# Scores moved in the first attention, puts moved in the sort, graph layers joined in one block each

### Which function is being tuned?

```python
x = layernorm(x)                      # with the layers around it
# layer 0: attention over each source node's edges
h = x @ W.T
alpha = leaky_relu(al[row] + ar[col]) # scores: two products of the rows
alpha = exp(alpha) * node_vec[col]
out = segment_sum(alpha * h[col], row) / segment_sum(alpha, row)
# layer 1: two gated convolutions, each
h = relu(fc1(x) + segment_sum(w * x[src], dst) @ conv + fc2(x) * fc3(x))
# layer 3: three mean layers, each
h = x @ Ws.T + segment_mean(x[src], dst) @ Wn.T + b
```

### What was edited?

Four edits. In the first attention the scores stand ahead of the products with the node vector in TensorE's stream. In the sort the rows of block b are put by six steps later, not three, and the last six puts follow the first two placing steps. The two convolutions share one block, and so do the three mean layers: one set of tiles, own semaphores for each layer, and between two layers every engine drains, raises `over` and waits until all five have. At each stage's end its semaphores are cleared at once and all engines meet at one more barrier; before, the clearing was put off by a stage.

```diff
-        k.turns.stage_over(nc, sems)
+        nc.clear_and_free_semaphores(sems)
+        nc.all_engine_barrier()
...
             def counting(b, s, turn):
                 beside(load_x, 0, False)(b, s, turn)
                 beside(store_x, 3, False)(b, s, turn)
-                if b >= 3:
-                    put_rows_by(b - 3)
+                if b >= 6:
+                    put_rows_by(b - 6)
 
             def placing(b, s, turn):
                 two_slots(load_keys)(b, s, turn)
-                take_rows_back(b, s, turn)
+                if b >= 4:
+                    take_rows_back(b, s, turn)
                 beside(load_x, 0, True)(b, s, turn)
                 beside(store_x, 3, True)(b, s, turn)
 
             all_blocks(EDGE_BLOCKS, counting, 4)
-            for b in range(EDGE_BLOCKS - 3, EDGE_BLOCKS):
+            for b in range(2):
+                placing(b, b, 0)
+            for b in range(EDGE_BLOCKS - 6, EDGE_BLOCKS):
                 put_rows_by(b)
-            for q in range(4):
-                sp.wait_ge(put_by[q], 16 * len(range(q, EDGE_BLOCKS, 4)))
-            all_blocks(EDGE_BLOCKS, placing, 4)
+            for b in range(4):
+                sp.wait_ge(put_by[b], 16 * len(range(b, EDGE_BLOCKS, 4)))
+                take_rows_back(b, b, 0)
+            for b in range(2, EDGE_BLOCKS):
+                placing(b, b % 4, b // 4)
...
+            def scores(b, s, turn):
+                pe.wait_ge(x_ready, b + 1)
+                if later(b, 1):
+                    pe.wait_ge(leaky_done, b)
+                pe.matmul(p_z[:, :], k.W["attLW"], xs[:, s % 2, :], start=True, stop=False)
+                pe.matmul(p_z[:, :], k.W["attRW"], xd[:, s % 2, :], start=False, stop=True).then_inc(z_done, 1)
+
             def products(b, s, turn):
                 if later(b, 1):
                     pe.wait_ge(asum_done, b)
...
                 ins.then_inc(nv_done, 1)
-                pe.wait_ge(x_ready, b + 1)
-                if later(b, 1):
-                    pe.wait_ge(leaky_done, b)
-                pe.matmul(p_z[:, :], k.W["attLW"], xs[:, s % 2, :], start=True, stop=False)
-                pe.matmul(p_z[:, :], k.W["attRW"], xd[:, s % 2, :], start=False, stop=True).then_inc(z_done, 1)
...
-            edge_steps([(2, turn_out), (0, turn_rows), (0, products)])
+            edge_steps([(2, turn_out), (0, turn_rows), (0, scores), (0, products)])
...
+        over = [sem(f"over{i}") for i in range(len(each) - 1)]
+        programs = [layer(k, tiles, sem, i, *e) for i, e in enumerate(each)]
         block = nc.Block()
         block.__enter__()
 
         @block.gpsimd
         def _(pool):
+            for i, layer_of in enumerate(programs):
+                if i >= 1:
+                    pool.wait_ge(over[i - 1], 5)
+                layer_of.on_pool(pool)
+                if i < len(over):
+                    pool.drain().then_inc(over[i], 1)
...
-        layer(nc, k, "conv1", k.x1, False, False, False, k.W["conv1"], ("gated", 1), k.x1, None, pair0)
-        layer(nc, k, "conv2", pair0, True, True, False, k.W["conv2"], ("gated", 2), pair0, None, k.apart)
+        layers(nc, k, "conv",
+               (k.x1, False, False, False, k.W["conv1"], ("gated", 1), k.x1, None, pair0),
+               (pair0, True, True, False, k.W["conv2"], ("gated", 2), pair0, None, k.apart))
...
-        k.turns.stage_over(nc, [])
-        nc.all_engine_barrier()
```

More of the change, by code:

```diff
@@ L51, with phase @@
     pass
[L54 to L73, removed]
 @contextmanager
-def phase(nc, k, title):
+def phase(nc, title):
     with ExitStack() as ctx:
@@ L88, in sem @@
         def sem(name):
[L89 removed]
+            sems.append(nc.alloc_semaphore(f"{title}_{name}"))
             return sems[-1]
         yield sb, ps, sem
[L93 removed]
+        nc.clear_and_free_semaphores(sems)
+        nc.all_engine_barrier()
 def run_blocks(eng, blocks, body, unroll=2):
@@ L150, in setup @@
     R = len(k.vec_names)
-    with phase(nc, k, "setup") as (sb, ps, sem):
+    with phase(nc, "setup") as (sb, ps, sem):
         rc = sb("rc", [P, 2, P], I32)
@@ L314, in sort_edges @@
     BOTH = range(2)
-    with phase(nc, k, "sort") as (sb, ps, sem):
+    with phase(nc, "sort") as (sb, ps, sem):
         def pair(name, shape, dt=F32):
@@ L692, in sorted_lists @@
     BOTH = range(2)
-    with phase(nc, k, "lists") as (sb, ps, sem):
+    with phase(nc, "lists") as (sb, ps, sem):
         def pair(name, shape):
@@ L847, in attend_layer0 @@
 def attend_layer0(nc, k, x):
-    with phase(nc, k, "layer0") as (sb, ps, sem):
+    with phase(nc, "layer0") as (sb, ps, sem):
         def ring(name, slots=2):
@@ L1098, in weave, with layer @@
                     f(b, b % 4, b // 4)
-def layer(nc, k, title, source, paired, relu, mean, weight, node, a_table, residual, pair):
+def layer(k, tiles, sem_of, number, source, paired, relu, mean, weight, node, a_table, residual, pair):
     gated = node[0] == "gated"
     W = 2 * D if paired else D
[L1109 to L1135, removed]
@@ new lines, in layer, with sem @@
+    rows, hs, same, scale, y, a, h, bb, ut, yo = (
+        tiles.rows[:, :, 0:TB * W], tiles.hs, tiles.same, tiles.scale, tiles.y, tiles.a[:, :, 0:TB * W], tiles.h, tiles.bb, tiles.ut, tiles.yo)
+    gate, prod, ot, total, p_x, p_y, p_t, p_o, p_m = (
+        tiles.gate, tiles.prod, tiles.ot, tiles.total, tiles.p_x, tiles.p_y, tiles.p_t, tiles.p_o, tiles.p_m)
+    def sem(name):
+        return sem_of(f"{name}_{number}")
+    rows_in = [sem(f"rows_in{s}") for s in range(RING)]
+    sent, lines_in, a_in, b_in, stored = ([sem(f"{n}{s}") for s in range(4)]
+                                          for n in ("sent", "lines_in", "a_in", "b_in", "stored"))
@@ new lines, in layer @@
+    rows_used, e_turned, msg_done, total_done, e_multiplied, y_ready = (
+        sem(n) for n in ("rows_used", "e_turned", "msg_done", "total_done", "e_multiplied", "y_ready"))
+    h_done, turned, ut_ready, m0_done, gates_done, gate_ready, prod_done, ot_done, turned_out, yo_ready = (
+        sem(n) for n in ("h_done", "turned", "ut_ready", "m0_done", "gates_done", "gate_ready", "prod_done", "ot_done", "turned_out", "yo_ready"))
+    LINES = 16 if mean else 32
+    apart = isinstance(pair, tuple)
@@ new lines, in layer, with on_pool, gather, scatter @@
+    rows_free = rows_used if paired else e_turned
+    a_free = h_done if paired else turned
+    ends, at_ends = (pair[1], k.at_end[1]) if apart else (pair.rearrange("r (h c) -> (r h) c", h=2), k.at_pair)
+    def on_pool(pool):
+        def gather(b):
+            if b >= RING:
+                pool.wait_ge(rows_free, b - RING + 1)
+            pool.nop(nofuse=True)
+            for j in range(TB):
+                t = b * TB + j
+                pool.indirect_dma_start(out=rows[:, b % RING, j * W:(j + 1) * W], out_offset=None, in_=source[0:NPAD, :],
+                                        in_offset=bass.IndirectOffsetOnAxis(ap=k.at_other[1][:, t:t + 1], axis=0)).then_inc(rows_in[b % RING], 16)
+        def scatter(b):
+            pool.wait_ge(y_ready, b + 1)
+            pool.nop(nofuse=True)
+            for j in range(TB):
+                t = b * TB + j
+                pool.indirect_dma_start(out=ends[:, :], out_offset=bass.IndirectOffsetOnAxis(ap=at_ends[:, t:t + 1], axis=0),
+                                        in_=y[:, b % 4, j * D:(j + 1) * D], in_offset=None).then_inc(sent[b % 4], 16)
+        for b in range(AHEAD):
+            gather(b)
+        for b in range(EDGE_BLOCKS):
+            scatter(b)
+            if b + AHEAD < EDGE_BLOCKS:
+                gather(b + AHEAD)
+        for s in range(4):
+            pool.wait_ge(sent[s], 16 * TB * len(range(s, EDGE_BLOCKS, 4)))
@@ new lines, in on_sp, with load_lines, load_a, load_b @@
+    def on_sp(sp):
+        def load_lines(b, s, turn):
+            if later(b, 4):
+                sp.wait_ge(total_done, b - 3)
+            cols = bass.ds(b * BLK, BLK)
+            sp.dma_start(same[:, s, :], as_row(k.same_dram[1][cols]).to_broadcast([P, BLK])).then_inc(lines_in[s], 16)
+            if not mean:
+                sp.dma_start(scale[:, s, :], as_row(k.weight_dram[cols]).to_broadcast([P, BLK])).then_inc(lines_in[s], 16)
+        def load_a(n, q, turn):
+            if later(n, 4):
+                sp.wait_ge(a_free, n - 3)
+            sp.dma_start(a[:, q % 4, :].rearrange("p (j c) -> p j c", j=TB), block_rows(a_table, n)).then_inc(a_in[q % 4], 16)
+        def load_b(n, q, turn):
+            if later(n, 4):
+                sp.wait_ge(yo_ready, n - 3)
+            sp.dma_start(bb[:, q % 4, :].rearrange("p (j c) -> p j c", j=TB), block_rows(residual, n)).then_inc(b_in[q % 4], 16)
+        def store(n, q, turn):
+            sp.wait_ge(yo_ready, n + 1)
+            sp.dma_start(block_rows(pair[0], n) if apart else block_rows(pair, n)[:, :, 0:D], yo[:, q % 4, :].rearrange("p (j c) -> p j c", j=TB)).then_inc(stored[q % 4], 16)
+        stages = [(0, 0, load_lines), ("n", 0, load_a)]
```

(275 more changed lines are left out.)

108 lines of the change are left out of this document (4 added, 104 removed).

### What did one profiled run look like?

The page is one execution under the profiler, slowest core; times in us unless marked ns, Lnnn a source line. Parts: engine busy times, 40 slices in busy tenths (PEclk is TensorE's granted clock), DMA queues, the critical chain, the costliest instruction groups (busy, mean ns, idle before and its releaser), DMA issues. The chain is left out here.

```text
span 6336.3 us, 85098 instructions
## 1 busy us (share of the span) xinstructions
PE 4354.1 (69%) x18381; PEld 2628.2 (41%) x18381; DVE 4129.0 (65%) x12945; ACT 2956.7 (47%) x6519; POOL 4251.0 (67%) x4626
## 2 busy tenths in 40 slices
PE   4578846665888788555888879999766566655520
PEld 1134424443555455333555544444444344434410
DVE  7799945655544566697887858888622244445568
ACT  2366634444444344476333338888533233322247
POOL 6767745554777777534777756666577777777766
PEclk7599967776999899899999989999888788888975
DMA  6776666663776788798333322323366588878989
GB/s 194 228 185 183 183 177 192 193 196 112 222 209 200 261 278 279 270 371 289 89 89 85 85 62 98 104 99 103 117 181 181 160 272 252 255 258 298 303 287 337
DMA packets 941671, 1257.41 MB, mean 198 GB/s; under 512 B 151661, under 2 KB 532920, under 8 KB 941272
## 3 DMA queue, kind: packets, MB, share of 16 engines
q1 hardware_dynamic: 789796, 992.72, 48.8%
q0 software_dynamic: 122304, 258.33, 13.4%
q10 hardware_dynamic: 29222, 2.38, 0.4%
HBM read 775.81 MB, written 477.69 MB: 198 GB/s over the span
## 5 line engine op out<-in xcount | busy, mean ns | idle before, releaser
L1147 POOL DMA_INDIRECT sage_rows<-pair,at_other x392 | 392.7, 1002 | 142.9 <-issue 139.5
L1246 PE MATMUL sage_p_m<-sage_ut,all_w 128*128 128x512 f32 x588 | 367.2, 711 | 151.4 <-DVE sage_ot L1357 147.3
L1155 POOL DMA_INDIRECT pair<-sage_y,at_pair x392 | 387.9, 990 | 119.4 <-issue 117.9
L1281 ACT ACTIVATE sage_ut<-sage_p_t 128x512 f32<-128x512 f32 x294 | 176.9, 602 | 512.0 <-PE sage_p_t L1232 507.7
L2035 PE MATMUL ffn_p_h<-ffn_xt,Wf 128*128 128x512 f32 x784 | 402.5, 596 | 3.0 <-ACT ffn_xt L2065 3.0
L2043 PE MATMUL ffn_p_f<-ffn_hidden,Wf 128*128 128x512 f32 x784 | 399.8, 592 | 0.0
L1357 DVE TENSOR_SCALAR sage_ot<-sage_p_m,vec 128x512 f32<-128x512 f32 x196 | 146.3, 747 | 338.5 <-PE sage_p_m L1246 335.1
L899 POOL DMA_INDIRECT x<-layer_y,at_end x196 | 191.7, 978 | 251.6 <-ACT layer_y L987 203.8
L2072 ACT ACTIVATE ffn_hidden<-ffn_p_h,vec 128x512 f32<-128x512 f32 x392 | 268.4, 685 | 143.5 <-PE ffn_p_h L2035 143.5
L1345 DVE SCALAR_TENSOR_TENSOR conv_prod<-conv_p_m,vec,conv_gate 128x512 f32<-128x512 f32 x196 | 146.9, 750 | 258.4 <-ACT conv_gate L1287 142.0
L1947 POOL TENSOR_TENSOR ffn_rstd<-ffn_shifted,neg_half 128x4 f32<-128x4 f32 x294 | 297.1, 1010 | 23.1
(11 more groups left out here) (329 smaller groups left out, 14639.3 us busy)
## 6 DMA issues: line engine op xcount, KB each, us to landing
sage_a<-pair SPq DMA_DIRECT2D x196, 512.0 KB, 6.9
pair<-layer_zeros SPq DMA_DIRECT2D x98, 512.0 KB
conv_a<-pair SPq DMA_DIRECT2D x98, 512.0 KB
pair<-sage_yo SPq DMA_DIRECT2D x196, 256.0 KB
sage_same<-same SPq DMA_DIRECT2D x147, 256.0 KB, 6.4
rows_with_vec<-sort_xv SPq DMA_DIRECT2D x97, 264.0 KB
x<-sort_xn SPq DMA_DIRECT2D x98, 256.0 KB
sort_key_row<-keys SPq DMA_DIRECT2D x98, 256.0 KB
```

The lines of the kernel that those rows point to most:

```text
L1147: pool.indirect_dma_start(out=rows[:, b % RING, j * W:(j + 1) * W], out_offset=None, in_=source[0:NPAD, :], in_offset=bass.IndirectOffsetO ...
L1155: pool.indirect_dma_start(out=ends[:, :], out_offset=bass.IndirectOffsetOnAxis(ap=at_ends[:, t:t + 1], axis=0), in_=y[:, b % 4, j * D:(j + ...
L1246: pe.matmul(p_m[0][:, :], k.W[f"fc{node[1]}1"] if gated else node[1], ut[:, q % 4, :], start=True, stop=True).then_inc(m0_done, 1)
```

### How long did it take before?

| | before |
|---|---|
| median of 3 runs | 6339.99 us (6339.12 to 6340.11) |
| profiled execution, its time | 6338.38 us |
| its span | 6336.3 us |
| busy: PE, DVE, ACT, POOL | 69%, 65%, 47%, 67% |
| first attention, 1200 to 1300 us: PE, DVE, ACT, POOL busy | 65, 58, 46, 58 us |
| the same stretch: granted TensorE clock | 0.74 |
| first mean layer, 4700 to 4800 us: POOL busy, clock | 76 us, 0.78 |
| counting in the sort, 100 to 200 us: DVE busy, clock | 88 us, 0.54 |

### What was expected?

With the upper clock, GpSimd was to bound the first attention. Terms: 160 + 27 + 10 - 10 = 187 us less (122 with the lower clock); forecast 6155 us, range 6105 to 6235.

### What happened to the run time?

The kernel now needs 2.4% less time.

The changed kernel takes 6186.36 us (median, 6183.77 to 6187.95) against 6339.56 us; the ratio is 0.9757, with a 95% interval of 0.9745 to 0.977. The profiled execution spans 6186.1 us, 150.2 less than before.

A forecast was written before the change was run, and what follows sets the result against it.

The forecast's parts named there:

- The scores can start 2 us earlier: First attention: scores ahead of the vector products let TensorE start at about 1210, not 1212.05; some 95 us over 48 blocks.
- the forecast's way to a slower time: First attention: scores waiting for ScalarE's copies delay the vector products; with barriers costing 5 us more each, about 6380 us.
- The upper clock stays, once the pause is 3 us: First attention: TensorE's pause shrinks to about 3 us and its upper clock then stays, held somewhat likelier than the lower.
- the forecast's two cases: Whole kernel: 187 us less if TensorE keeps the upper clock, 122 us less with the lower.
- The loop falls under GpSimd's pace, GpSimd bounds, 160 us: First attention: with the upper clock GpSimd bounds; at most 203.8 us of its waiting go, put at 160 us.
- Three borders save 9 us each by joining layers: Mean layers: GpSimd's 11.97 us idle shrinks as no block is left and entered; about 9 us per border, 27 us.
- The sort gains 10 us: Sort: SyncE's 62.9 us wait for fetched rows delays node loads; with VectorE nearly full, 10 us are gained.
- One more barrier at the end of each stage, 10 us: Stage ends: each added barrier costs time, the one at the end showing a 1.1 us wait; about 10 us in all.

### Why the total was near, though two of its terms were not

The main cause of the measured outcome is the move of the scores in the first attention: with that edit alone the kernel takes 6178.9 us instead of 6339.4, and with everything else but that edit 6346.6. TensorE no longer stands still while the scores' inputs lie ready, and a block's round of the loop fell from 13.66 to 10.24 us. The stage went from 702.2 to 544.0 us, 158.2 us less; the whole span lost 150.2 us, so the other stages together took 8 us more. The forecast was 6155 us with a range of 6105 to 6235 (its own terms give 6340 - 187 = 6153); measured were 6186.36. That the total is near rests on one large term, 160 us, whose size was put and not worked out.

**The scores can start 2 us earlier: right.** The forecast took it from the row in which TensorE stood 5.02 us for the running sum, while the turned rows lay ready at 1209.93 us. Before, 1212.05 - 1204.91 = 7.14 us passed from the copy of the third product to TensorE's next start; after, 1201.06 - 1195.99 = 5.07 us. That is 2.07 us of the 3.42 that a block of the loop lost (13.66 to 10.24 us), some 99 us over 48 blocks where 95 were forecast. The running sum was also there when the scores were through, as forecast. The vector products do start later in the round, 1204.28 - 1195.99 = 8.29 us behind the copy and not 7.14, which was the forecast's way to a slower time; but the scores no longer follow them, and the round as a whole got shorter.

**The upper clock stays, once the pause is 3 us: wrong.** The pause did shrink, from 5.02 to 2.95 us, but the granted clock still fell to 0.50 within it and came back only when the scores were nearly done. TensorE's work on the chain nevertheless shrank by 1.35 us (3.42 - 2.07), some 65 us over 48 blocks, because the level now rises before the vector products and the third product, and before the change it rose only within the third product. What the clock was worth shows in two pairs of runs. With the pause filled by five useless matmuls, in the old order, the kernel took 6210.4 us, 129 less than before. In the new order, with a quarter of GpSimd's starts in this stage replaced by reads of SyncE, three such matmuls took it from 6185.8 to 6150.3 us. So order and clock are not two gains to be added: the pause that the new order shortens is also what lowers the clock. The measured gain of 153 us lies between the forecast's two cases, 187 us with the upper clock and 122 with the lower.

The Trainium skill describes this on its page TensorE: Matmul & The Clock Gate, in the section on HAM oscillation: in a matmul loop that waits for a DMA in each round, the wait lets the clock fall, and each round begins at half rate again. The trace agrees for a loop that waits for ScalarE's copies, with 0.50 granted when the scores start and 1.00 when they have ended.

**The loop falls under GpSimd's pace, GpSimd bounds, 160 us: the size near (158.2), the step wrong.** The loop of ScalarE and TensorE takes 10.24 us: ScalarE works without a pause from the copy at 1195.99 to 1201.01 us (1.28 us of that is the load of an activation table), then TensorE from 1201.06 until the next copy at 1206.23. It stayed just above GpSimd's pace, for GpSimd's eight starts take 10.19 us (its gathers at 1189.94 and 1200.13 us, one block apart). With a quarter of these starts taken away the time stayed at 6185.8 us; so the loop, not GpSimd, held the changed kernel. With three useless matmuls in the pause instead, the loop fell to 9.47 us and the time to 6169.8, and GpSimd became the bound: TensorE waited for gathers from about the middle of the stage on. With both edits it took 6150.3 us. That the fit of 160 us is so close is luck: it was put somewhere below the 203.8 us that GpSimd waited, with no pace of GpSimd worked out, and the loop came to rest 0.05 us from that pace by chance.

**Three borders save 9 us each by joining layers: wrong, 0.7 us each.** GpSimd's hole went from 11.97 to 11.31 us. The forecast laid it to leaving and entering a block. The instructions of the border's own line, which the forecast did not look at, name it: GpSimd's drain, before and then after (count, shortest, median, longest ns, first and last start).

```profile
L1376 POOLq DRAIN  x5: 9192/9196/9205, 2080.6 to 6100.0; - x5
```

```profile
L1384 POOLq DRAIN  x3: 9194/9200/9204, 1925.0 to 5421.8; - x3
```

9.2 of the 12 us are that one instruction, and the joined form has it too, since every engine drains before it raises its mark. Only 0.7 us went with leaving and entering the block. Whether a mark without the drain would do was not tried.

**The sort gains 10 us: wrong, it ends 2 us later.** GpSimd's last scatter of the sort starts at 837.88 us and not at 835.87. The wait that the move was to remove, SyncE's for fetched rows, stayed (62.9 to 62.1 us). VectorE's waits for the loads of nodes hardly fell, as its row between 60 and 360 us shows before and then after (total, times, longest): the one long wait only moved, from its end at 320.8 us to 340.3.

```profile
DVE sort_stats L450 <- DMA sort_xv<-in_x: 32.3, 21, 16.5
```

```profile
DVE sort_stats L434 <- DMA sort_xv<-in_x: 31.4, 16, 15.7
```

In the changed kernel the rows of a block are put by in DRAM six steps later and not three, so the first go out only in step six; the fetches, which need a free slot among four, therefore stood still for 18.84 us at the start. The last fetch started at 324.1 us and not at 308.0. VectorE had the places of the first block ready earlier (322.2 and not 329.8 us), but the rows had to come back from DRAM first, at 329.70 + 2.59 = 332.29 us, and so the first scatter started at 333.53 us, where it had started at 330.51. The timeline of the changed kernel shows the hole in GpSimd's fetches, the rows taken back and the first scatter, and the rows for 300 to 360 us (busy us of PE, PEld, DVE, ACT, POOL, the granted clock, the DMA share and GB/s), before and after, show VectorE's work moved ahead and then missing behind:

```profile
73.05 0.94 POOL L645 DMA_INDIRECT sort_with_row<-in_x,at_key  x1 [18.84 <-DMA source_rows<-sort_with_row]
...
329.70 2.59 SPq L392 DMA_DIRECT2D sort_with_row<-source_rows  x4
...
333.53 1.01 POOL L661 DMA_INDIRECT sorted<-sort_with_row,sort_place  x1 [8.51 <-issue]
```

```profile
300.00:330.00 30.00, 11.61 (x39) 5.43 (x38) 12.24 (x57) 8.51 (x29) 6.78 (x8) 0.72 0.47 147
330.00:360.00 30.00, 24.33 (x96) 12.19 (x96) 28.80 (x155) 20.56 (x70) 22.78 (x23) 1.00 0.68 182
```

```profile
300.00:330.00 30.00, 22.46 (x87) 10.88 (x86) 23.90 (x117) 16.84 (x56) 16.41 (x18) 1.00 0.55 165
330.00:360.00 30.00, 13.91 (x49) 7.00 (x49) 18.07 (x96) 12.45 (x42) 20.37 (x21) 0.72 0.66 202
```

**One more barrier at the end of each stage, 10 us: of the right size, and not taken apart.** SyncE waits 6.8 us at ten of them, at most 1.2 us at one. Without the barriers and with the scores moved, the kernel took 6178.9 us against 6186.4; but that run also lacks the joined layers and the new sort, so the 7 us are theirs together.

Of the 187 us forecast, then, 160 came out as 158, and the other 27 (27 + 10 - 10) as 8 us lost. Of these, 2.9 lie ahead of the first attention and 5.2 in the second convolution; what made that one longer is not shown.

### What carries over to other kernels?

Ask of each wait in an engine's stream which other work behind it has its inputs already; a product that waits for a late sum should not stand ahead of one that doesn't, above all where the pause also lowers TensorE's clock. Before joining stages to save a border, look which instruction fills the border: here one drain of GpSimd is 9.2 of 12 us, and joining keeps it. A floor read from one engine's pace is no proof that this engine bounds; relieve it and see.

### What was not expected of the hardware?

GpSimd's drain takes 9.2 us at the borders of these layers (9.19 to 9.21 us in eight of them), while those of VectorE, ScalarE and TensorE's queue there take 0.6 to 1.2 us. In the kernel before it was 6.6 us behind the sort's scatters and 8.9 us behind the second attention's, but 0.5 us behind the lists and 1.1 us behind the node pass, stages in which GpSimd starts no indirect transfers; so the length goes with those transfers, though why is not shown. And useless matmuls can pay: five in each block, 4.46 us of TensorE time in the trace, made the old order 129 us faster, because the matmuls behind them ran at the upper clock.
